# Last stage: y kept in the output and added to by accumulating transfers, instead of added on GpSimd from a scratch tensor

## The diff under test

The scratch tensor is gone: y is stored straight into `out`. For chunks 0 to 7 GpSimd computes nothing any more; it issues a transfer that adds `result` to what lies in `out` as it is stored. For chunks 8 and 9 y is loaded back from `out` into the two slots of `load_ring`, VectorE adds it to `result` behind each half's transform, and SyncE stores the sum plainly. There are five `result` buffers instead of three, and the two extra y buffers are gone.

```diff
-RESULTS = 3
-Y_SLOTS = 4
+RESULTS = 5
+BY_HAND = 2
...
-    y_dram = nc.dram_tensor("y_scratch", [OWN, P, CT * POS], F32).ap()
...
+        FIRST_BY_HAND = OWN - BY_HAND
...
-                    sp.dma_start(y_dram[s // 2][:, t * POS:(t + 1) * POS], y_out[t][:]).then_inc(y_stored[t], 16)
+                    sp.dma_start(out[s // 2][:, t * POS:(t + 1) * POS], y_out[t][:]).then_inc(y_stored[t], 16)
...
-                sp.dma_start(y_slot(u), y_dram[u]).then_inc(y_loaded[u % Y_SLOTS], 16)
+                sp.dma_start(slot(u % BY_HAND), out[u].rearrange("p (r c) -> p r c", c=C)).then_inc(y_loaded[u % BY_HAND], 16)
...
-            load_y(0)
-            load_y(1)
...
-            for u in range(2, Y_SLOTS):
-                load_y(u)
+            load_y(FIRST_BY_HAND)
             store_y(LAST_OWN)
-            for u in range(OWN):
+            load_y(FIRST_BY_HAND + 1)
+            for u in range(FIRST_BY_HAND, OWN):
                 for t in range(CT):
...
+                    sp.wait_ge(added[t], u - FIRST_BY_HAND + 1)
+                    sp.dma_start(out[u][:, t * POS:(t + 1) * POS], result_of(u, t)).then_inc(hand_stored, 16)
...
+            def add_y(u, t):
+                dve.wait_ge(y_loaded[u % BY_HAND], 16)
+                dve.wait_ge(haar_done[t], u + 1)
+                r = result_rows(u, t)
+                dve.tensor_tensor(r, y_of(u, t), r, ALU.add).then_inc(added[t], 1)
...
             for u in range(OWN):
                 for t in range(CT):
                     butterfly(u, t)
+                    if u >= FIRST_BY_HAND:
+                        add_y(u, t)
...
-            for u in range(OWN):
-                pool.wait_ge(y_loaded[u % Y_SLOTS], 16 * fills(u, Y_SLOTS))
+            for u in range(FIRST_BY_HAND):
                 for t in range(CT):
+                    pool.wait_ge(y_stored[t], 16 * (u + 1))
                     pool.wait_ge(haar_done[t], u + 1)
-                    share = LAST_SHARE if u == LAST_U and t == CT - 1 else JC
-                    r = result_rows(u, t)[:, 0:share]
-                    pool.tensor_tensor(r, y_rows(u)[:, t, 0:share], r, ALU.add).then_inc(added[t], 1)
+                    pool.dma_start(out[u][:, t * POS:(t + 1) * POS], result_of(u, t),
+                                   accum_op=ALU.add).then_inc(out_stored[u % RESULTS], 16)
```

More of the change, by code:

```diff
@@ L190, in build @@
             result = [result_even, result_odd] + [sb(f"result{k}", [P, CT, 4, PX], F32, area) for k in range(2, RESULTS)]
-            more_y = [sb(f"more_y{k}", [P, TILES, C], F32, area) for k in range(Y_SLOTS - 2)]
         psum = ctx.enter_context(nc.psum_tensor("psum", [P, 8, 512], F32))
@@ L218, in build @@
         pos_loaded = sems("pos_loaded", 2)
-        y_loaded = sems("y_loaded", Y_SLOTS)
+        y_loaded = sems("y_loaded", BY_HAND)
         sig_loaded = sems("sig_loaded", GATES - 1)
@@ L222, in build @@
         out_stored = sems("out_stored", RESULTS)
+        hand_stored = sem("hand_stored")
         sig_stored = sem("sig_stored")
@@ L307, in build @@
         added = sems("added", CT)
-        last_added = sem("last_added")
         block = ctx.enter_context(nc.Block())
@@ L316, in slot4, with y_of @@
             return slot(k).rearrange("p (t r) c -> p t r c", t=CT)
[L319 to L324, removed]
+        def y_of(u, t):
+            return slot4(u % BY_HAND)[:, t]
         def key_hi_of(s):
@@ L424, in build, with result_of @@
         LATE_OWN = own_of(STAGE2_PIECES).start
-        LAST_U = OWN - 1
-        LAST_SHARE = 2
+        def result_of(u, t):
+            return result[u % RESULTS][:, t].rearrange("p a n -> p (a n)")
         def result_rows(u, t):
-            return result[u % RESULTS][:, t].rearrange("p a n -> p (a n)").rearrange("p (r c) -> p r c", c=C)
+            return result_of(u, t).rearrange("p (r c) -> p r c", c=C)
+        FIRST_BY_HAND = OWN - BY_HAND
         @block.sync
@@ L525, in load_y @@
                     sp.wait_ge(y_stored[t], 16 * (u + 1))
-                sp.dma_start(y_slot(u), y_dram[u]).then_inc(y_loaded[u % Y_SLOTS], 16)
+                sp.dma_start(slot(u % BY_HAND), out[u].rearrange("p (r c) -> p r c", c=C)).then_inc(y_loaded[u % BY_HAND], 16)
             sp.wait_ge(keys_ready, S * PIECES)
-            load_y(0)
-            load_y(1)
-            for t in range(CT):
-                sp.wait_ge(attn_done[t], S * JC)
-            for u in range(2, Y_SLOTS):
-                load_y(u)
+            load_y(FIRST_BY_HAND)
             store_y(LAST_OWN)
-            for u in range(OWN):
+            load_y(FIRST_BY_HAND + 1)
+            for u in range(FIRST_BY_HAND, OWN):
                 for t in range(CT):
[L542 to L550, removed]
+                    sp.wait_ge(added[t], u - FIRST_BY_HAND + 1)
+                    sp.dma_start(out[u][:, t * POS:(t + 1) * POS], result_of(u, t)).then_inc(hand_stored, 16)
             for k in range(RESULTS):
-                sp.wait_ge(out_stored[k], 16 * (CT * len(range(k, OWN, RESULTS)) + (k == LAST_U % RESULTS)))
+                sp.wait_ge(out_stored[k], 16 * CT * len(range(k, FIRST_BY_HAND, RESULTS)))
+            sp.wait_ge(hand_stored, 16 * CT * BY_HAND)
         @block.vector
```

## The program it belongs to

```python
y = einsum('bchw,oc->bohw', gamma * attention(x) + x, conv_w) + conv_b
ll, lh, hl, hh = haar_dwt(y)
fused = relu(bn1(conv1x1(concat([ll, lh, hl, hh]), fusion_w)))
spatial = sigmoid(conv7x7(mean_and_max(fused))) * fused
gated = sigmoid(mlp(mean(spatial)) + mlp(max(spatial))) * spatial
p = relu(bn2(conv1x1(gated, proj_w)))           # 4 * 256 channels
out = haar_idwt(p[:C], p[C:2*C], p[2*C:3*C], p[3*C:]) + y
```

## The kernel as it stood

| | value |
|---|---|
| time, median of 3 runs (lowest to highest) | 798.36 us (779.01 to 816.6) |
| the profiled execution's own time | 783.17 us |
| its span on the slowest core (cores: 765.4 to 780.4) | 780.4 us |
| PE, DVE, ACT, POOL busy over the span | 89%, 71%, 45%, 48% |
| chain of waits from 655 us to the end: `pairs`, `result` | 61.5%, 15.4% |
| first and last start of a `pairs` instruction | 663.4 us, 770.6 us |

### One profiled run, no edit

One profiled execution on the slowest core, in us unless ns is written; L12 is line 12 of the kernel. 1 busy time (PEld: TensorE's weight loads), 2 busy tenths in 40 slices (PEclk: granted clock), 3 DMA queues, 4 the chain that ended last, 5 costly groups with the idle time before them and its releaser, 6 DMA issues.

```text
span 780.4 us, 11338 instructions; the slowest of 8 cores (765.4 to 780.4 us)
## 1 busy us (share of the span) xinstructions
PE 692.8 (89%) x4423; PEld 649.2 (83%) x4423; DVE 555.1 (71%) x801; ACT 353.9 (45%) x484; POOL 376.6 (48%) x133
## 2 busy tenths in 40 slices
PE   1899999999988999999998999999979989997720
PEld 0788888888877999999997998899979988997620
DVE  5987767786648384848374767757564657999998
ACT  2343332333255564646454665457544518743330
POOL 2976655555354363636261545454441410456564
PEclk9999999999989999999999999999999999999965
DMA  8644432333643546454637541933453028466823
GB/s 228 206 167 142 145 106 100 135 135 135 203 135 135 202 136 203 135 203 136 202 82 257 164 148 61 302 132 121 156 169 135 1 46 326 133 219 222 268 102 135
DMA packets 59699, 124.21 MB, mean 159 GB/s; under 512 B 2736, under 2 KB 37696, under 8 KB 56576
## 3 DMA queue, kind: packets, MB, share of 16 engines
q1 hardware_dynamic: 59648, 123.51, 47.7%
HBM read 97.26 MB, written 26.23 MB: 158 GB/s over the span
## 4 chain that ended last, share of the span: by engine, by line
PE 67%; DVE 21%; DMA 8%; issue 3%; ACT 1%; SPq 0%; DVEq 0%; ACTq 0%
PE psum L1310 39%; PE psum L1223 21%; DVE pairs L882 10%; DMA load_ring<-in_x_keys 4%; DVE result L888 2%; DMA early_rows<-in_x_rows 2%; PE psum L1363 2%; PE psum L1250 1%; DVE load_ring L687 1%; PE psum L1190 1%; DVE maps L763 1%; DVE maps L764 1%; DMA sig_all<-sig_scratch 1%; DVE tile_max L614 1%; DMA sig_scratch<-sig 1%
## 5 line engine op out<-in xcount | busy, mean ns | idle before, releaser
L942 POOL TENSOR_TENSOR key_lo<-load_ring,key_hi 128x1024 fp32r<-128x1024 f32 (+1 forms) x57 | 109.3, 1936 | 198.0 <-ACT key_hi L1034 198.0
L1310 PE MATMUL psum<-vq_hi,key_hi 128*128 128x258 f32 x380 | 109.1, 287 | 1.1 <-ACT key_maxT L1002 1.1
L1310 PE MATMUL psum<-vq_hi,key_lo 128*128 128x258 f32 x380 | 108.4, 285 | 0.0
L1310 PE MATMUL psum<-vq_lo,key_hi 128*128 128x258 f32 x380 | 108.4, 285 | 0.0
L1310 PE MATMUL psum<-o_hi,g_hi 128*128 128x320 f32 x320 | 103.9, 325 | 0.0
L1310 PE MATMUL psum<-o_lo,g_hi 128*128 128x320 f32 x320 | 100.4, 314 | 0.0
L1310 PE MATMUL psum<-o_hi,g_lo 128*128 128x320 f32 x320 | 100.1, 313 | 0.0
L744 DVE RECIPROCAL attn_inv<-psum 128x2 f32<-128x2 f32 x100 | 17.0, 170 | 109.9 <-PE psum L1310 109.9
L748 DVE SCALAR_TENSOR_TENSOR out<-psum,attn_inv,out 128x256 f32<-128x256 f32 x200 | 87.6, 480 | 3.5
L948 POOL TENSOR_TENSOR o_lo<-out,o_hi 128x1280 fp32r<-128x1280 f32 x20 | 75.8, 3791 | 28.2 <-ACT o_hi L1042 28.2
L1310 PE MATMUL psum<-fused_split,p_hi 128*128 128x320 f32 x320 | 75.1, 324 | 12.9 <-ACT comp L1167 12.4
(11 more groups left out here) (167 smaller groups left out, 1676.0 us busy)
## 6 DMA issues: line engine op xcount, KB each, us to landing
out<-in_x_pos SPq DMA_DIRECT2D x20, 1280.0 KB, 8.0
load_ring<-in_x_keys SPq DMA_DIRECT2D x20, 1280.0 KB, 8.0
load_ring<-in_x_rows SPq DMA_DIRECT2D x10, 1280.0 KB, 7.4
y_scratch<-y_out SPq DMA_DIRECT2D x20, 640.0 KB, 4.0
out<-result SPq DMA_DIRECT2D x19, 640.0 KB, 3.9
load_ring<-y_scratch SPq DMA_DIRECT2D x6, 1280.0 KB, 7.9
late_rows<-in_x_rows SPq DMA_DIRECT2D x5, 1280.0 KB, 8.5
early_rows<-in_x_rows SPq DMA_DIRECT2D x4, 1280.0 KB, 7.6
```

What stands on the lines that cost most here:

```text
L942: pool.tensor_tensor(piece_of(by_place(key_lo_of(s)), n), piece_of(slot4(s % 2), n), piece_of(by_place(key_hi_of(s)), n).bitcast(F32), ALU ...
L1310: last = pe.matmul(dst, a, x, start=(n == 0), stop=(n == 3 * len(pairs_) - 1))
```

## Timing with the edit

Run time went down by 5.2%.

The changed kernel takes 738.7 and 738.9 us against 778.6 to 780.7 us before: a ratio of 0.9478, 95% interval 0.9459 to 0.9497, about 41 us faster. The profiled execution took 738.89 us, its span is 736.5 us (core 5).

The account below looks back on a forecast made before the run. VectorE, held up by GpSimd's addition, was taken to bound the last stage, TensorE next. VectorE ending at 736 us put the end near 739; 2.8 us between span and time made 742, 3 for stalls 745 us, range 731 to 778.

Parts of the forecast that it names:

- What bound the stage: Last stage: VectorE bounds it, busy 19.58 of 20 us; two `pairs` instructions take 4.11 us beside GpSimd's addition, else 1.56.
- The new pace: Last stage without GpSimd's arithmetic: a half costs VectorE 3.14 us; TensorE bounds next at 3.45 us a half.
- The four additions on VectorE: Last four halves: VectorE's adds of about 1.6 us each make these halves 4.7 us each.
- The accumulating transfer: Stores into `out`: 1.55 us for 640 KB at peak rate may double to 3.1 us, still under TensorE's 3.45.
- The way to a slower kernel: Rival, last stage: accumulating transfers take 8 us each, VectorE waits for buffers, time about 798 us; chance of slower 0.10.
- The sum: End of kernel: VectorE ends at 736 us, the last store near 739 us instead of 780.4, about 41 us less.
- The 3 us added for stalls: Whole kernel: an allowance of 3 us for stalls on top of 742 us.

## Looking back

### Why the prediction was right, and where a term was off

The main cause of the gain: GpSimd's addition stopped VectorE, the engine that paced the last stage. With that addition cut from 1280 elements a partition to 8 in the kernel before, which leaves y out of nearly the whole output and changes nothing else, the kernel took 735.4 us instead of 780. With a GpSimd addition of 1280 elements put ahead of each accumulating transfer in the changed kernel it took 768.9 us (one run) instead of 738.8. The accumulating transfer matters because it takes the addition off both engines.

- **What bound the stage.** The prediction held that VectorE paced it, and only because two `pairs` instructions (the first step of the inverse transform) took 4.11 us beside GpSimd's addition and 1.56 us without it. This was right, and its guess at the mechanism, the two engines' access to SBUF, fits: a `pairs` instruction of 0.82 us that met a GpSimd addition of 2.76 us ended 0.68 us after it. It did nearly all of its work once GpSimd was done, so it is a stop and not a sharing. The Trainium skill says the same ("SBUF — State Buffer", section "SBUF: two separate sides"): the port pair that VectorE and GpSimd share is held by one of them for a whole instruction, also against a VectorE instruction with two SBUF inputs. By that rule the trace agrees; that it is this port pair, no run here shows by itself.
- **The new pace.** The prediction gave VectorE 3.14 us a half (half a chunk, of which there are 20), and took TensorE as the next bound at 3.45 us. TensorE did become the bound, at 3.52 us a half, with 20.00 of 20 us busy at full clock. The count of matmuls in a 20 us window had given a value 2% too small.
- **The four additions on VectorE.** For the last two chunks VectorE adds y itself. The prediction put these four halves at 4.7 us each; 4.73 us was measured (718.06 to 722.79 us).
- **The accumulating transfer.** This term was mis-sized. The prediction doubled the 1.55 us of a store at peak rate to 3.1 us and held it to be under TensorE's pace. It took 4.1 us of the DMA engines' time, above the 3.52 us at which they are issued, so a backlog grew and one landed after 14.1 us (median; 20.0 us at most). The forecast did not suffer from this, for a reason that the prediction had not worked out: buffers and time enough for a backlog. With plain stores in its place the time was 740.5 us, no less. With three result buffers instead of five VectorE waited up to 4.7 us for them. The last two chunks, whose stores are plain, gave the backlog time as well: the last accumulating transfer was issued at 713.6 us and landed within 20.0 us, before the end at 736.5 us; no run shows the kernel without them. The Trainium skill puts the cost of an addition in the DMA engines down to a second source read, which halves the rate ("Collectives: The Full Stack", section "The bandwidth ceiling: the fold count and why AG ≠ RS ≠ AR"; measured there as 1.93 between AllGather and ReduceScatter). The direction agrees here, but the ratio is 2.5 (66 us against 26 us for the same 10.49 MB), so the measurement decides.
- **The way to a slower kernel.** The prediction's strongest rival was an accumulating transfer of 8 us, with VectorE waiting for its buffers. It took 4.1 us, about half of that, and with five buffers VectorE waited for none.
- **The sum.** 739 us of span were forecast and 736.5 measured, and this closeness is in part luck. The prediction let the stage start where it had started before, and it began 5.3 us earlier on the slowest core (first `pairs` at 658.1 us against 663.4), for a reason that no run shows. Against that, VectorE's stretch from there to its end took 74.3 us and not 72.6, and the last store 4.2 us and not 3. The 3 us added for stalls did not come. The time of 738.8 us lies within the range of 731 to 778 us, 6 us under the 745 us forecast.

### What to carry to other kernels

Before giving GpSimd a share of VectorE's elementwise work, look at how long VectorE's own instructions take beside it: here a half took VectorE 3.14 us with no addition at all, 4.74 us when it made the addition itself, and 5.64 us when GpSimd made it. So the help cost 2.5 us a half, and doing the work 1.6. An addition into an output that is written anyway can go into the transfer, if the DMA engines have the time and if enough buffers cover its late landing; here the last pieces were also finished in another way, whose worth was not measured. When the pacing engine is relieved, work out the pace of the next one: here it was 3.52 us, and what came below that no longer counted.

### What the runs showed of the hardware that was not expected

- The stop goes both ways. Earlier in the changed kernel, in a part that the change leaves alone, both engines make an elementwise subtraction of this size, each for its own half of the tile `o_lo`. Where VectorE started 0.58 us after GpSimd, VectorE took 3.73 us instead of 1.48. Where it started only 0.03 us after, GpSimd took 4.32 us instead of the 2.89 us of one that VectorE's subtraction did not meet, 1.43 us more, which is about VectorE's 1.48 us:

```profile
243.17 2.95 POOL L931 TENSOR_TENSOR o_lo<-out,o_hi 128x1280 fp32r<-128x1280 f32 x1 [8.54 <-ACT o_hi L1024]
243.75 3.73 DVE L735 TENSOR_TENSOR o_lo<-out,o_hi 128x1280 fp32r<-128x1280 f32 x1
...
292.66 4.32 POOL L931 TENSOR_TENSOR o_lo<-out,o_hi 128x1280 fp32r<-128x1280 f32 x1 [0.47 <-ACT o_hi L1024]
292.69 1.48 DVE L735 TENSOR_TENSOR o_lo<-out,o_hi 128x1280 fp32r<-128x1280 f32 x1
...
411.96 2.89 POOL L931 TENSOR_TENSOR o_lo<-out,o_hi 128x1280 fp32r<-128x1280 f32 x1 [0.48 <-ACT o_hi L1024]
```

- The DMA engines were busy all the time (share 1.03 to 1.05) at 160 GB/s with accumulating transfers. With plain stores and reloads, in the kernel before without its GpSimd arithmetic, they moved 323 GB/s at a share of 1.03:

```profile
680.00:700.00 20.00, 20.00 (x139) 20.00 (x138) 17.72 (x23) 14.11 (x23) 1.20 (x6) 1.00 1.03 323
```

- VectorE was not visibly slowed while GpSimd prepared the accumulating transfers. Such an issue kept GpSimd busy for 0.86 us, against 0.53 us for a plain one, and two `pairs` instructions stayed at 1.56 us:

```profile
681.89 0.86 POOL L946 DMA_DIRECT2D out<-result  x1 [2.66 <-DVE result L868]
```

- The addition of 1280 elements a partition took GpSimd 3.1 to 3.5 us in the kernel before, with two tiles read, and 2.76 us with one read twice; VectorE needed 1.49 us.
